# Weight codes in bit-transposed order, table splitting moved off GpSimd, a strided masking read, and a regrouped first convolution

## The diff under test

The codes stay in the byte order that the bit transposition leaves: feature i lies at place 128*(i mod 8) + i div 8. So the low halves are stored straight from the masked words, and ScalarE only widens the whole codes, in order. The features of `ys` are put into the same order by the masking, which reads PSUM and the mask in steps of 8. The table splitting moves from GpSimd to ScalarE (copies) and VectorE (subtractions); the two products for the exponentials and one for K move from GpSimd to VectorE. On VectorE the bit transposition comes first, the phase products after it, and the first two one-hot compares ahead of the products that make K. On ScalarE the codes come ahead of exponentials and sines. In the first quad alone the convolution lies in three groups behind units 6, 7 and 8.

```diff
@@ sync
-            sp.wait_ge(pool_parts, 1)
+            sp.wait_ge(dve_lo, 1)
+            sp.dma_start(code_lo..., q_lo.bitcast(U8)...).then_inc(lo_stored, 16)
+            sp.wait_ge(lut_cast, 6)
+            sp.wait_ge(pad_made, 1)
             sp.dma_start(lut_parts..., parts...).then_inc(parts_stored, 16)
-            sp.wait_ge(act_lo, 8)
-            sp.dma_start(code_lo..., codes_lo).then_inc(lo_stored, 16)
@@ gpsimd
+            pl.memset(parts[:, :, :, 3 * A17:LW], 0.0).then_inc(pad_made, 1)
-            pl.tensor_tensor(tp[0], *over(3, cc(C_R32, 32)), ALU.mult).then_inc(pool_pow, 1)
-            pl.tensor_tensor(tp[1], *over(3, cc(C_R1, 32)), ALU.mult).then_inc(pool_pow, 1)
-            for part in range(3):
-                link(pl.tensor_copy(high_part, lut_t), pl.tensor_copy(low_part, lut4_in.unsqueeze(3)))
-                if part < 2:
-                    link(pl.tensor_tensor(lut_t, lut_t, high_part, ALU.subtract),
-                         pl.tensor_tensor(lut4_in.unsqueeze(3), lut4_in.unsqueeze(3), low_part, ALU.subtract))
-            pl.wait_ge(act_big, 5)
-            pl.tensor_tensor(tp[4], tp[4], tp[1], ALU.mult).then_inc(qc_ready, 1)
@@ scalar
+            def lut_part(part):
+                ac.activation(parts[..., A17 * part:A17 * part + 16], lut_t, ACT.Copy).then_inc(lut_cast, 1)
+                ac.activation(parts[..., A17 * part + 16:A17 * part + 17], lut4_in..., ACT.Copy).then_inc(lut_cast, 1)
+            ac.wait_ge(lut_loaded, 32)
+            lut_part(0)
             ...
+            ac.wait_ge(dve_lo, 1)
+            for o in range(8):
+                ac.activation(codes[:, o], src[:, o], ACT.Copy).then_inc(act_code, 1)
+            ac.wait_ge(lut_rest, 2)
+            lut_part(1)
             for i, (base, shift) in enumerate(...):
                 ac.activation(tp[2 + i], tp[base], ACT.Identity, bias=cc(shift)).then_inc(act_shift, 1)
+            ac.wait_ge(lut_rest, 4)
+            lut_part(2)
             for i in range(2):
                 ac.activation(tp[i], tp[i], ACT.Exp).then_inc(act_big, 1)
-            ac.wait_ge(dve_lo, 1)
-            for o in range(8):
-                ac.activation(codes_lo[:, o].rearrange("p (w k j) -> p w k j", ...), src[:, o], ACT.Copy)
             for i in range(3):
                 ac.activation(tp[2 + i], tp[2 + i], ACT.Sin, scale=TWO_PI).then_inc(act_big, 1)
-            for o in range(8):
-                ac.activation(codes[:, o].rearrange("p (w k j) -> p w k j", ...), src[:, o], ACT.Copy)
@@ tensor, quad
-                    if u == 1:
+                    if u == (6 if first else 1):
                         (waits for ut and toe)
-                    for bank, j in after.get(u, ()):
+                    for bank, j in (after_first if first else after).get(u, ()):
+            after_first = {6: ((1, 0), (1, 1), (1, 2), (1, 3)), 7: ((1, 4), (1, 5), (1, 6), (1, 7)),
+                           8: ((0, 0), (0, 1), (0, 2), (0, 3))}
@@ vector
-            (tp[5], tp[6] products)
             (bit transposition, three rounds; q_lo)
+            lut_remainder(0)
+            (tp[5], tp[6] products)
+            ve.tensor_tensor(tp[0], *over(3, cc(C_R32, 32)), ALU.mult).then_inc(pow_made, 1)
+            ve.tensor_tensor(tp[1], *over(3, cc(C_R1, 32)), ALU.mult).then_inc(pow_made, 1)
+            lut_remainder(1)
             ...
+            (oh[0], oh[1] compares)
             ve.wait_ge(act_big, 5)
+            ve.tensor_tensor(tp[4], tp[4], tp[1], ALU.mult).then_inc(qc_ready, 1)
             (four products that make tp[2])
-            (oh[0], oh[1] compares)
@@ vector, quad, u == 9
-            ve.tensor_tensor(ys, ps[:, 0:2, :].rearrange("p x l -> p (x l)"), mask, ALU.mult)
+            ve.tensor_tensor(ys.rearrange("p (k i) -> p k i", k=KC),
+                             ps[:, 0:2, :].rearrange("p x (i k) -> p k (x i)", k=KC),
+                             mask.rearrange("p (i k) -> p k i", k=KC), ALU.mult)
```

More of the change, by code:

```diff
@@ L190, in build_kernel @@
         codes = w01[:, 5120:9216].bitcast(BF16).rearrange("p (o i) -> p o i", o=8)
-        codes_lo = w01[:, 9216:11264].bitcast(U8).rearrange("p (o i) -> p o i", o=8)
         lut_in = w01[:, 11264:13312].rearrange("p (o a b) -> p o a b", o=8, a=16)
+        lut_t = lut_in.rearrange("p o a b -> p o b a")
         lut4_in = w01[:, 13312:13440].rearrange("p (o b) -> p o b", o=8)
@@ L248, in build_kernel @@
         act_id = sem("act_id"); act_dup = sem("act_dup"); act_ex = sem("act_ex"); act_big = sem("act_big")
-        act_code = sem("act_code"); pool_pow = sem("pool_pow"); pool_parts = sem("pool_parts")
+        act_code = sem("act_code"); pow_made = sem("pow_made"); pad_made = sem("pad_made")
         act_shift = sem("act_shift")
-        act_lo = sem("act_lo"); code_t_ready = sem("code_t_ready")
+        lut_cast = sem("lut_cast"); lut_rest = sem("lut_rest"); code_t_ready = sem("code_t_ready")
         dve_lo = sem("dve_lo"); dve_ssm = sem("dve_ssm"); dve_k = sem("dve_k")
@@ L320, in _ @@
                          ).then_inc(aw_in, 16)
-            sp.wait_ge(pool_parts, 1)
+            sp.wait_ge(dve_lo, 1)
+            sp.dma_start(code_lo.rearrange("(o p) i -> p o i", p=P), q_lo.bitcast(U8).rearrange("p (o i) -> p o i", o=8)
+                         ).then_inc(lo_stored, 16)
+            sp.wait_ge(lut_cast, 6)
+            sp.wait_ge(pad_made, 1)
             sp.dma_start(lut_parts.rearrange("(o p) w -> p o w", p=P), parts.rearrange("p o b w -> p o (b w)")
                          ).then_inc(parts_stored, 16)
-            sp.wait_ge(act_lo, 8)
-            sp.dma_start(code_lo.rearrange("(o p) i -> p o i", p=P), codes_lo).then_inc(lo_stored, 16)
             sp.wait_ge(masks_ready, 1)
@@ L506, in _ @@
                              a["L0_cond_D"].rearrange("(q hh) -> hh q", hh=4)[hh:hh + 1, :]).then_inc(d_in, 16)
[L507 to L512, removed]
-            pl.tensor_tensor(tp[0], *over(3, cc(C_R32, 32)), ALU.mult).then_inc(pool_pow, 1)
-            pl.tensor_tensor(tp[1], *over(3, cc(C_R1, 32)), ALU.mult).then_inc(pool_pow, 1)
[L516 to L527, removed]
-            for part in range(3):
-                high_part, low_part = (parts[:, :, :, A17 * part:A17 * part + 16],
-                                       parts[:, :, :, A17 * part + 16:A17 * part + 17])
-                link(pl.tensor_copy(high_part, lut_t), pl.tensor_copy(low_part, lut4_in.unsqueeze(3)))
-                if part < 2:
-                    link(pl.tensor_tensor(lut_t, lut_t, high_part, ALU.subtract),
-                         pl.tensor_tensor(lut4_in.unsqueeze(3), lut4_in.unsqueeze(3), low_part, ALU.subtract))
-            pl.sem_inc(pool_parts, 1)
-            pl.wait_ge(act_big, 5)
-            pl.tensor_tensor(tp[4], tp[4], tp[1], ALU.mult).then_inc(qc_ready, 1)
             pl.wait_ge(masks_ready, 1)
@@ L646, in _ @@
             ac.activation(sm[:, 8], sm[:, 5], ACT.Sin, scale=TWO_PI).then_inc(act_ex, 1)
+            def lut_part(part):
+                ac.activation(parts[:, :, :, A17 * part:A17 * part + 16], lut_t, ACT.Copy).then_inc(lut_cast, 1)
+                ac.activation(parts[:, :, :, A17 * part + 16:A17 * part + 17], lut4_in.unsqueeze(3), ACT.Copy
+                              ).then_inc(lut_cast, 1)
+            ac.wait_ge(lut_loaded, 32)
+            lut_part(0)
             ac.wait_ge(aw_full, 1)
@@ L651, in _ @@
             ac.activation(lim_sb[:, R1_:R1_ + E], ps[0:R1_, 3, 64:72], ACT.Copy).then_inc(aw_done, 1)
+            ac.wait_ge(dve_lo, 1)
+            src = w01[:, 0:2048].bitcast(U8).rearrange("p (o i) -> p o i", o=8)
+            for o in range(8):
+                ac.activation(codes[:, o], src[:, o], ACT.Copy).then_inc(act_code, 1)
+            ac.wait_ge(lut_rest, 2)
+            lut_part(1)
             for i, (base, shift) in enumerate(((5, C_PHI4), (5, C_PHI), (6, C_NPHI4))):
@@ L655, in _ @@
                 ac.activation(tp[2 + i], tp[base], ACT.Identity, bias=cc(shift)).then_inc(act_shift, 1)
+            ac.wait_ge(lut_rest, 4)
+            lut_part(2)
             for i in range(2):
-                ac.wait_ge(pool_pow, i + 1)
+                ac.wait_ge(pow_made, i + 1)
                 ac.activation(tp[i], tp[i], ACT.Exp).then_inc(act_big, 1)
-            ac.wait_ge(dve_lo, 1)
-            src = q_lo.bitcast(U8).rearrange("p (o j w k) -> p o w k j", o=8, j=8, w=32)
-            for o in range(8):
-                ac.activation(codes_lo[:, o].rearrange("p (w k j) -> p w k j", w=32, k=4), src[:, o], ACT.Copy
-                              ).then_inc(act_lo, 1)
             for i in range(3):
@@ L667, in _ @@
                 ac.activation(tp[2 + i], tp[2 + i], ACT.Sin, scale=TWO_PI).then_inc(act_big, 1)
-            src = w01[:, 0:2048].bitcast(U8).rearrange("p (o j w k) -> p o w k j", o=8, j=8, w=32)
-            for o in range(8):
-                ac.activation(codes[:, o].rearrange("p (w k j) -> p w k j", w=32, k=4), src[:, o], ACT.Copy
```

(31 more changed lines are left out.)

## What the kernel has to compute

```
# L0 "cond": a long convolution per channel h, with a masked input
K = 2*einsum('hn,hnl->hl', Cs, exp(dtA*arange(L))).real        # (64, 1024)
y = irfft(rfft(K)*rfft(x*mask)) + x*mask*D ; y = y*mask        # (32, 64, 1024)
# L0 "ffn": weights from 8 bit planes and two tables per output row
code[o,i] = sum_p ((qweight[p,o,i//32] >> (i%32)) & 1) << p
w_l, w_h = lut4[o, code & 15], lut8[o, code]                   # (1024, 1024) each
x1 = x + where(norm(y) > 64, y @ w_h.T, y @ w_l.T) + bias
# L1: out = x1 + ffn(cond(x1)), two dense layers with low-rank terms
```

## Where the time went without the edit

| | |
|---|---|
| time, median of 3 | 1230.67 us (1223.67 to 1232.12) |
| the profiled execution's own time | 1226.39 us |
| its span | 1224.6 us |
| TensorE / VectorE / ScalarE / GpSimd busy | 85% / 46% / 21% / 25% |
| stretch 0 to 59.5 us: TensorE / VectorE / ScalarE / GpSimd busy | 1.70 / 46.63 / 15.54 / 42.71 us |
| stretch 59.5 to 102.3 us: the same | 7.94 / 38.67 / 42.33 / 19.18 us |
| first quad, 102.3 to 149.5 us: TensorE, VectorE busy | 29.61, 22.53 us of 47.20 |
| second quad, 149.5 to 175.1 us: TensorE, VectorE busy | 22.23, 21.33 us of 25.60 |

### Profiler output for the unedited kernel

One profiled execution on the slowest core, in us unless ns is written; L12 is line 12 of the kernel. 1 busy time (PEld: TensorE's weight loads), 2 busy tenths in 40 slices (PEclk: granted clock), 3 DMA queues, 4 the chain that ended last, 5 costly groups with the idle time before them and its releaser, 6 DMA issues.

```text
span 1224.6 us, 22529 instructions
## 1 busy us (share of the span) xinstructions
PE 1041.3 (85%) x7798; PEld 735.8 (60%) x7798; DVE 564.8 (46%) x1267; ACT 254.8 (21%) x684; POOL 305.8 (25%) x261
## 2 busy tenths in 40 slices
PE   0003889888898898859999999999999889999998
PEld 0003556666566566634444544489999668677776
DVE  5984788888888888831001333323110012311211
ACT  3194122222222222210001111112111441001000
POOL 6732433443334433312333333310000000000000
PEclk9998899999999999969999999999999999999999
DMA  5123556665555655348444344253411540332221
GB/s 122 56 90 89 144 149 174 177 183 156 153 166 174 178 169 158 108 157 238 121 126 112 112 113 126 101 123 74 49 32 58 182 159 1 113 118 78 99 95 52
DMA packets 181191, 149.54 MB, mean 122 GB/s; under 512 B 117165, under 2 KB 145325, under 8 KB 181016
## 3 DMA queue, kind: packets, MB, share of 16 engines
q1 hardware_dynamic: 167816, 121.57, 35.5%
q0 software_dynamic: 7472, 26.88, 6.4%
q10 hardware_dynamic: 5856, 0.44, 0.3%
HBM read 117.27 MB, written 33.68 MB: 123 GB/s over the span
## 4 chain that ended last, share of the span: by engine, by line
PE 76%; DVE 9%; issue 6%; ACT 5%; DMA 2%; ACTq 1%; DVEq 1%; SPq 0%; POOL 0%; POOLq 0%
PE ps L1007 26%; PE ps L988 19%; PE ps L881 12%; PE ps L897 9%; DVE ps L1282 3%; PE ps L1047 2%; PE ps L1103 2%; PE ps L961 1%; ACT w L663 1%; ACT w L670 1%; DVE act L1298 1%; DVE w L1172 1%; PE ps L1035 1%; DVE w L1174 1%; ACT w L686 1%
## 5 line engine op out<-in xcount | busy, mean ns | idle before, releaser
L881 PE MATMUL ps<-ruv,act 128*128 128x136 bf16 x3072 | 215.0, 228 | 44.6 <-ACT w L686 44.4
L881 PEld LDWEIGHTS ps<-ruv,act 128*128 128x128 bf16 x3072 | 191.7, 101 | 95.8 <-ACT w L686 57.9
L1282 DVE COPY_PREDICATED ps<-w,ps 128x384 f32<-128x384 uint8 (+7 forms) x768 | 209.9, 325 | 74.1 <-PE ps L881 65.5
L988 PE MATMUL ps<-w,act 128*128 x544 | 240.8, 598 | 0.9 <-ACT act L750 0.8
L1007 PE MATMUL ps<-mt,xs 128*128 128x512 f32 x768 | 184.5, 399 | 0.0
L988 PEld LDWEIGHTS ps<-w,act 128*128 128x128 f32 x544 | 102.4, 192 | 120.8 <-issue 120.8
L1007 PEld LDWEIGHTS ps<-mt,xs 128*128 128x128 f32 x768 | 144.9, 189 | 36.6 <-issue 7.4
L562 POOL TENSOR_TENSOR ruv<-w,cst 128x408 bf16<-128x408 bf16 x128 | 118.7, 949 | 149.8 <-PE ps L881 110.2
L897 PE MATMUL ps<-ruv,w 128*32 128x512 f32 (+3 forms) x1536 | 142.1, 496 | 13.9 <-DMA ruv<-k_pad 13.8
L1007 PE MATMUL ps<-w2t,xs 128*128 128x356 f32 (+1 forms) x864 | 140.5, 324 | 0.0
L1007 PEld LDWEIGHTS ps<-w2t,xs 128*128 128x128 f32 x864 | 140.0, 188 | 0.5 <-issue 0.5
(11 more groups left out here) (201 smaller groups left out, 825.8 us busy)
## 6 DMA issues: line engine op xcount, KB each, us to landing
ruv<-k_pad SPq DMA_DIRECT2D x128, 256.0 KB, 4.0
act<-code_lo SPq DMA_DIRECT2D x128, 128.0 KB
act<-x_rows SPq DMA_DIRECT2D x32, 512.0 KB, 4.3
ruv<-sorted_rows SPq DMA_DIRECT2D x17, 520.0 KB, 3.4
w<-in_x SPq DMA_DIRECT2D x64, 128.0 KB, 4.2
out_rows<-act SPq DMA_DIRECT2D x16, 512.0 KB, 2.9
w<-in_L_ffn_W SPq DMA_DIRECT2D x8, 512.0 KB, 5.8
w<-in_L_cond_W SPq DMA_DIRECT2D x8, 512.0 KB, 6.4
```

What stands on the lines that cost most here:

```text
L881: mm = pe.matmul(ps[:, 2 + 2 * j + g, at:at + A17 * 8], oh[pr % 2][:, g, k * P:k * P + P], lb[pr % 2][:, g, part].rearrange("p o a -> p (o ...
L988: mm = pe.matmul(ps[:, bank, :], y_t[j % 2][:, k], w01[:, bass.ds(kind * (KC * L) + (L * k + TC * half), TC)], start=(k == 0), stop=(k == ...
L1282: ve.copy_predicated(rows[:, :, :, 0:w], m.unsqueeze(3).broadcast_to([P, 2, 8 * (end - first), w]), rows[:, :, :, w:2 * w]).then_inc(mux[s ...
```

## Forecast, written ahead of the run

The prediction placed the change on the chain ahead of the steady quads, where TensorE hardly works. K's matmul 17 us earlier and 8 us off the first quad's wait made 25 us less: 1206 us, 8 times in 10 between 1193 and 1217.

## Timing with the edit

Change in run time: -0.39%.

The changed kernel took 1221.39 us, the kernel before 1225.7 us (medians of 20 runs each, 1218.35 to 1225.97 and 1222.72 to 1232.12). The ratio is 0.9961, 95% interval 0.9949 to 0.9973: 0.4% faster, some 4 us of the 25 that were forecast.

A forecast was written before the change was run, and what follows sets the result against it.

The forecast's parts named there:

- K's matmul 17 us earlier: Ahead of the steady quads: the matmul that makes K starts near 85 us instead of 102.4, 17 us less.
- ScalarE's table copies: Added work on ScalarE in the preparation: copies of the tables, about 9 us.
- the sines end: On ScalarE in the preparation: the sines were to end near 61 us instead of 81.4.
- VectorE's added work: In the preparation: four products and the table remainders move to VectorE, some 14 us.
- The one-hot compares: On VectorE, ahead of the products that make K: they come first and wait for replicated codes; no size given.
- the five products that make K: Ahead of K's matmul: they meet GpSimd's block products, as the one of 6.65 us did.
- The first quad 8 us shorter: First quad: about five more units run while the Toeplitz rows travel, trimming TensorE's wait of 13.69 us by some 8.
- Later quads keep their pace if the masking stays at 1.21 us: Quads after the first: no change of pace, on condition that the masking still takes 1.21 us.
- The warning: Masking in 16 quads: PSUM read in steps of 8 takes four times as long, 3.6 us more each, ending near 1263.

## Review

### Why the prediction was wrong

The forecast was 1206 us (1193 to 1217), 25 us less than the 1230.67 us that three runs of the kernel before had given; measured were 1221.39 against 1225.7 in 20 runs each, 4.3 us less.

**K's matmul 17 us earlier: right in the sum.** It was to start near 85 us instead of 102.4, and started at 83.64. The reordering of the low codes (15.1 us of ScalarE) is gone, the whole codes take 7.68 us instead of 14.8 and lie ahead of the sines, and without GpSimd's table splitting the bit transposition runs from 13.97 to 28.7 us. Some of its terms were off, in both directions. ScalarE's table copies took 13.7 us, not about 9, and the sines end at 62.4 us, not near 61; VectorE's added work is three products, not four, and took 15.7 us with the table remainders, not 14. The one-hot compares were to wait for the replicated codes, but followed VectorE's instruction before them at once, at 67.2 us. And the five products that make K were to be slowed by GpSimd's block products, as one of 6.65 us was before; they took 2.3 to 3.0 us each, though GpSimd was busy for 9.5 of their 14 us. That the start came out within 1.4 us is in part luck. VectorE's shift-and-mask of 128x1024 integers took 5.62 us beside the busy GpSimd and 0.69 without it. The Trainium skill's page "SBUF — State Buffer" (section "SBUF: two separate sides") says that VectorE's two-port modes and GpSimd exclude each other from one shared pair of ports for whole instructions; the trace agrees: the slow one, from 29.24 to 34.86 us, began while this subtraction of GpSimd's ran and ended 0.55 us after it.

```profile
28.55 5.76 POOL L533 TENSOR_TENSOR w<-w,ruv 128x2048 f32<-128x2048 f32 x1
```

**The first quad 8 us shorter: right.** A quad is one of the 16 repeated stages, of 12 units each. With the first quad's convolution behind units 6 to 8, TensorE's wait for the Toeplitz rows (K, loaded back from memory) fell from 13.69 to 5.73 us. Both terms together show at the second quad's start: 123.3 us instead of 149.6, 26.3 us earlier.

**"Later quads keep their pace if the masking stays at 1.21 us": the step that failed.** The masking, VectorE's product of the convolution's result in PSUM with the mask, entered the sum at nothing on this condition, a cost for which the forecast had no row. It took 1.957 us, and a quad 27.29 us instead of 25.71. Over 14 quads that is 22.2 us (382.1 against 359.9), nearly all that the preparation had gained. This is the main cause of the outcome, and two runs show it from both sides: with the masking alone put back in order, the changed kernel took 1198.68 us and a quad 25.73; with the strided masking alone put into the kernel before, that kernel went from 1227.86 to 1250.94 us.

**The warning pointed at the wrong operand.** The strongest way to a slower kernel was to be the PSUM read in steps of 8, at four times its time, a factor that no run shows. With the mask stored once in the new order, so that PSUM alone is read in steps of 8, the masking took 1.21 us and the kernel 1201.54 us. What costs is the bfloat16 mask in SBUF, read with 16 bytes from one element to the next: 1.957 us instead of 1.211. Both figures stand beside a PSUM read in steps; that a strided mask costs as much beside a PSUM read in order is not shown. The Trainium skill's page "SBUF — State Buffer" (section "Door 1: The DMA port swizzle") says that SBUF has 16-byte lines and that each access to a new line costs more unless a line is hit at least twice. That fits: every element of the mask lies in a line of its own. The same page of the Trainium skill also puts the free step at up to 8 bfloat16 elements; here just that step cost 62%, and the measurement decides.

**A cost of 0.75 us became 1.59.** The weighing counted an instruction's own time only. In the 14 quads TensorE stood idle for 55.86 us instead of 41.58 (the stretch less its busy time), 1.02 us more a quad. That is how the masking's 0.75 us reach it, and the delay of a copy of two elements behind the masking, which went from 0.153 to 0.539 us in the median, as it now comes while GpSimd's block products run. TensorE was also busy for 326.24 us instead of 318.32 with the same matmuls, 0.57 us more a quad, and the granted clock of the stretch went from 0.97 to 0.94: in 10 of the 14 quads the 12 matmuls behind the wait took 1.54 us, where before most took 0.88 and none more than 1.39. With the copy put ahead of the masking, the copy took 0.156 us and the kernel 1213.97; TensorE's idle time fell to 48.00 us, its busy time stayed at 326.20. So the slower matmuls come with the longer masking and not with the copy. How much of them goes with the clock, and how much with other shifts in the order of the work, no run separates.

### What to carry to other kernels

When a reordering is moved into an instruction of a repeated stage, look at every operand's step in bytes, and ask whether the constant ones can be stored in the new order once; here that is the difference between 1221.39 and 1201.54 us. Price a longer instruction on the chain with what comes behind it: who will now run at the same time on a neighbouring engine, and how long the matmul engine will stand still. A gain in the preparation counts once, a loss in a loop as often as it turns: 1.59 us in each of 14 quads, of which the instruction's own time is 0.75, took back 22.2 of 26.3 us.

### What the runs showed of the hardware that was not expected

Reading float32 from PSUM 32 bytes apart was as fast as in order (1.211 us for 128x1024 in both), while a bfloat16 operand in SBUF read 16 bytes apart, beside that PSUM read, made the same instruction 1.62 times as long (1.957 us). The table subtraction of the changed kernel, with its float32 table read and written 64 bytes apart, hints at the same: 3.63 and 3.66 us for 128x2048, where products of that size beside it took 2.29.

```profile
37.35 2.29 DVE L1165 TENSOR_TENSOR act<-w,cst 128x2048 f32<-128x2048 f32 x1
...
41.76 3.66 DVE L1154 TENSOR_TENSOR w<-w,ruv 128x2048 f32<-128x2048 f32 x1
```

TensorE's clock differed between quads with nearly the same waits. Two quads of the changed kernel by windows, from the first matmul behind the wait on (stretch, us, then busy us and instructions of TensorE, weight loads, VectorE, ScalarE, GpSimd, then granted clock, DMA share, GB/s):

```profile
254.90:259.00 4.10, 4.08 (x30) 4.02 (x31) 3.01 (x8) 1.71 (x6) 1.73 (x2) 0.50 0.47 131
173.20:176.80 3.60, 3.57 (x53) 3.50 (x54) 3.17 (x9) 1.61 (x6) 1.73 (x2) 1.00 0.72 195
```

In the first, after a wait of 3.12 us, the granted clock is 0.50, the lower level of 1.2 GHz, and 30 matmuls fill 4.1 us; in the second, after a wait of 2.75 us, it is 1.00, the 2.4 GHz level, and 53 fill 3.6. In a third quad of the same kernel a wait of 3.12 us, too, was followed by 12 matmuls in 0.88 us:

```profile
282.80 0.88 PE L859 MATMUL ps<-ruv,act 128*128 128x136 bf16 x12 [3.12 <-ACT w L664]
```

With the copy ahead of the masking, a wait of 2.72 us was followed by a granted clock of 0.70 over 5.6 us. So waits of nearly the same length went either way.
